# A routed expert layer: two expert tiles transposed ahead of the last routing, and the table operations spread over more tiles

**Profiler page.** The page is one execution under the profiler, slowest core; times in us unless marked ns, Lnnn a source line. Parts: engine busy times, 40 slices in busy tenths (PEclk is TensorE's granted clock), DMA queues, the critical chain, the costliest instruction groups (busy, mean ns, idle before and its releaser), DMA issues.

```text
span 882.4 us, 21305 instructions
## 1 busy us (share of the span) xinstructions
PE 741.0 (84%) x6322; PEld 643.2 (73%) x6322; DVE 676.2 (77%) x1837; ACT 475.4 (54%) x1199; POOL 282.7 (32%) x313
## 2 busy tenths in 40 slices
PE   3555788888885776897899999999999999998893
PEld 3555355555555765876889999999998999997682
DVE  6999699999963688776757777777776777775597
ACT  5995677777635675653334444444444444443253
POOL 8400000000000457777734544544422222223010
PEclk9999699999997676568999999999999999999796
DMA  9850444445616944459999999899999999893999
GB/s 270 223 162 1 130 148 152 165 142 175 172 64 237 227 133 145 128 152 292 254 278 280 267 264 263 266 264 261 269 254 335 323 260 273 262 262 116 353 319 200
DMA packets 156240, 192.82 MB, mean 219 GB/s; under 512 B 78235, under 2 KB 125262, under 8 KB 153036
## 3 DMA queue, kind: packets, MB, share of 16 engines
q1 hardware_dynamic: 127048, 109.40, 44.7%
q10 hardware_dynamic: 15448, 51.04, 17.4%
q0 software_dynamic: 13632, 31.03, 11.2%
HBM read 151.05 MB, written 40.34 MB: 217 GB/s over the span
## 4 chain that ended last, share of the span: by engine, by line
PE 60%; DVE 23%; issue 8%; DMA 3%; ACT 3%; SPq 2%; DVEq 0%; ACTq 0%; POOL 0%; POOLq 0%
PE PS L1296 21%; PE PS L1308 19%; DVE W L1357 8%; PE PS L1334 4%; DVE W L1388 3%; DVE W L1423 3%; PE PS L1090 3%; PE PS L1186 2%; PE PS L1201 2%; DMA R<-xs 2%; PE PS L1214 2%; PE PS L1110 2%; SPq L719 2%; PE PS L1054 1%; DVE st L1464 1%
## 5 line engine op out<-in xcount | busy, mean ns | idle before, releaser
L1296 PEld LDWEIGHTS PS<-R,W 128*128 128x128 f32 x1808 | 223.1, 195 | 17.2 <-DVE R L1640 11.9
L1296 PE MATMUL PS<-R,W 128*128 128x128 f32 x1808 | 225.1, 278 | 9.7 <-DVE R L1640 9.7
L992 ACT ACTIVATE R<-PS,b1T 128x128 f32<-128x128 f32 x350 | 102.9, 367 | 233.9 <-PE PS L1296 233.8
L1308 PE MATMUL PS<-W,R 128*128 x904 | 213.9, 380 | 0.0
L610 POOL DMA_INDIRECT ys<-W,R x113 | 109.7, 971 | 230.9 <-DVE W L1692 228.5
L1308 PEld LDWEIGHTS PS<-W,R 128*128 128x128 f32 x904 | 163.6, 191 | 17.4
L1357 DVE TENSOR_TENSOR W<-R,W 128x3136 bf16<-128x3136 bf16 (+1 forms) x104 | 157.2, 1571 | 0.7 <-PE PS L1070 0.7
L890 ACT ACTIVATE W<-PS 128x1024 f16<-128x1024 f32 x104 | 106.2, 1023 | 38.0 <-PE PS L1090 32.0
L603 POOL DMA_INDIRECT xs<-W,slot_i x98 | 101.8, 1039 | 75.0 <-DVE slot_i L1522 46.3
L1090 PE MATMUL PS<-W,table 114*128 114x512 f16 x208 | 66.3, 403 | 26.3 <-DVE W L1388 25.9
L595 POOL MEMSET R<- 128x261 f32 x1 | 0.3, 317 | 226.4 <-PEq L1132 226.4
(11 more groups left out here) (264 smaller groups left out, 1028.9 us busy)
## 6 DMA issues: line engine op xcount, KB each, us to landing
W<-in_L_ffn_w ACTq DMA_DIRECT2D x96, 512.0 KB, 5.0
W<-key_rows SPq DMA_DIRECT2D x26, 784.0 KB
W<-in_L_ffn_w SPq DMA_DIRECT2D x33, 512.0 KB, 8.5
R<-xs SPq DMA_DIRECT2D x113, 130.5 KB
W<-ys SPq DMA_DIRECT2D x4, 2048.0 KB, 13.0
R<-xs SPq DMA_DIRECT2D x224, 32.0 KB
XH<-in_x SPq DMA_DIRECT2D x6, 896.0 KB, 11.7
W<-xs SPq DMA_DIRECT2D x116, 32.0 KB
```

The costliest lines, as they stand in the source:

```text
L992: last = act.activation(HT3[:, u, j, :], up_out(u, j), ACT.Relu, bias=b1T[:, ds(e, 1), j])
L1296: last = nc.tensor.matmul(up_out(u, j), W1S[b][:, k, j * P:(j + 1) * P], XT3[:, u, k, :], start=(k == 0), stop=(k == 1))
L1308: last = nc.tensor.matmul(PS[:, 6 * u, 0:C], HT3[:, u, j, :], wt2(e * W2COLS, j), start=(j == 0), stop=(j == 3))
```

**Starting point.**

| | before |
|---|---|
| median of 3 runs | 892.42 us (891.14, 892.42, 905.38) |
| span of the profiled execution | 882.4 us |
| mean granted TensorE clock | 0.913 |
| TensorE matmuls busy | 741.0 us (84%) |
| VectorE busy | 676.2 us (77%) |
| ScalarE busy | 475.4 us (54%) |
| GpSimd busy | 282.7 us (32%) |
| up projections (L1296) | 397.9 to 809 us, 1808 matmuls |

**Task.**

```python
x = x + _L0_gnn_ref(_layernorm(x), edge_index, W1, b1, W2, b2)      # x: 6250 x 256
x = x + _L0_ffn_ref(_layernorm(x)[None], gate_w, gate_b, w1, b1, w2, b2, gamma, beta)[0]

# _L0_ffn_ref: H = 256, F = 512, E = 16, K = 2
gate_logits = x @ gate_w + gate_b
topk_vals, topk_idx = jax.lax.top_k(gate_logits, K)
topk_w = jax.nn.softmax(topk_vals, axis=-1)
h = jax.nn.relu(jnp.einsum('bsh,ehf->bsef', x, w1) + b1)
expert_out = jnp.einsum('bsef,efh->bseh', h, w2) + b2
sel = jnp.take_along_axis(expert_out, topk_idx[:, :, :, None], axis=2)
moe = jnp.sum(topk_w[..., None] * sel, axis=2)
y = x + moe
return (y - mean(y)) / jnp.sqrt(var(y) + EPS) * gamma + beta
```

**Modification.** On VectorE the transposes of tiles 0 and 1 both stand ahead of the last group's routing. On TensorE the last group's counting matmuls come after the up projection of tile 1, not of tile 0. The table operations a, b, c, d and e, which stood in tiles 1, 2, 3, 3 and 5, stand in tiles 2, 3, 4, 5 and 7, and TensorE's part in them moves from tile 4 to tile 6.

```diff
                 for t in range(MT):
                     up(t)
-                    if t == 0:
+                    if t == 1:
                         prefix(NDG - 1)
                     if t >= 1:
                         if t == SOON:
                             pe.wait_ge(tables_out, 4)
                         e_down, e_next = e_next, expert_of(mybir.EngineType.PE, t)
                         down(t - 1, e_down)
-                    if t == 4:
+                    if t == 6:
                         turn_tables()
                 down(MT - 1, e_next)
...
                 home_of(0)
                 home_of(1)
                 turn_x(0)
+                turn_x(1)
                 last_route()
                 dve.wait_ge(b2_in, 16)
                 share_of(0)
...
                     e = expert_of(mybir.EngineType.DVE, t)
-                    if t + 1 < MT:
+                    if t >= 1 and t + 1 < MT:
                         turn_x(t + 1)
                     if t >= SOLO:
                         relu(t, e)
...
                     if t >= 1:
                         weigh_out(t - 1)
                     base_of(t, e)
-                    if t == 1:
+                    if t == 2:
                         tables_a()
-                    elif t == 2:
+                    elif t == 3:
                         tables_b()
-                    elif t == 3:
+                    elif t == 4:
                         tables_c()
+                    elif t == 5:
                         tables_d()
-                    elif t == 5:
+                    elif t == 7:
                         tables_e()
                 weigh_out(MT - 1)
```

**Estimate beforehand.** TensorE was taken to set the pace from the first expert tile. About 1.2 us from the order and 0.8 us from the tables sum to 2 us, halved by tile 10's DMA wait to 1 us: 891.3 us, range 887.5 to 894.5 us.

**After the run.** Faster: a run takes 0.56% less time than it did.

| | before | after |
|---|---|---|
| median of 20 runs | 892.31 us (884.99 to 905.38) | 887.58 us (879.46 to 892.77) |
| ratio after to before, 95% interval | | 0.9944 [0.9919, 0.9969] |
| span of the profiled execution | 882.4 us | 886.3 us |
| mean granted TensorE clock, profiled execution | 0.913 | 0.909 |

The changed kernel is faster by 0.56%, 5.0 us by the ratio, with 2.8 to 7.2 us in the interval. The profiled execution of before was one of its quickest: its span is 882.4 us, while its median time is 892.31 us. So the spans of the two profiles say the opposite of the times, and stages are compared here from the start of tile 0's up projection, which came at 397.86 us before and at 400.60 us after.

A forecast was written before the change was run, and what follows sets the result against it.

The forecast's parts named there:

- the waits of TensorE for VectorE in the first tiles: At the start TensorE isn't saturated: tile 1 waits until 405.60 us for its transpose; later waits 1.92 and 2.20 us.
- the term of the spread tables: Table operations in early tiles: spreading removes no operation but gives VectorE slack, about 0.8 us of TensorE's 1.92 us wait.
- The order of the transposes: Tiles 0 to 2: tile 1's projection starts near 401.2 us; of 4.4 us taken away, about 1.2 us is left.
- the last placement 2.6 us later: VectorE's last routing: placement begins about 2.6 us later, behind the delayed counting matmuls; later VectorE work moves too.
- The wait for rows at tile 10: DMA wait at tile 10: queues as full as before, so it may take back half the 2 us, leaving 1 us.
- TensorE never waits later on: Full-clock steady state: TensorE never waits, so a microsecond won ahead of it is won at the end.
- The strongest way to slower: Last placement 3 us later, last group's scatters queue, loads from tile 13 on wait: 896 us; slower by over 2%: 0.02.

**Why the prediction was right or wrong.**

**The main cause.** The change took 887.58 us for 892.31 us, ratio 0.9944 [0.9919, 0.9969], and spreading the table operations makes the gain. With the tables alone spread, and the transposes and counting matmuls left as they were, the kernel took 886.22 us, ratio 0.9942 [0.9905, 0.9979], and in a second set of runs, with one wait at tile 1 filled by idle matmuls, 886.44 us, ratio 0.9953 [0.9920, 0.9986]. With the order of transposes and counting matmuls alone it took 889.67 us, ratio 0.9990 [0.9959, 1.0021]. Within the spreading it is most likely the parting of the third and the fourth block, c and d, that counts. With the whole change but these two back in one tile the kernel took 888.94 us, ratio 0.9996 [0.9963, 1.0028], although every block still came a tile later than before. This last step is less firm than the first: the intervals overlap, the two kernels were not run side by side, and its ratio close to 1 owes much to the kernel before, which took 889.77 us on that chip and 891.6 to 892.3 us on the others. What supports it is the whole set: the six sets of runs with c and d parted gave ratios of 0.9942 to 0.9958, the three sets of other variants with them in one tile 0.9963 to 0.9996.

**The direction was right.** The forecast was a small gain, and it said that the waits of TensorE for VectorE in the first tiles are what the change acts on. Both traces of the changed kernel show the gap between tiles 0 and 1 closed and the 1.92 us wait behind c and d replaced by shorter ones. That the gain comes out of the length of these waits, as the forecast had it, is not what the runs show.

**The step that failed: the term of the spread tables was mis-sized.** The forecast gave it "one more tile's slack", 0.8 us of the 1.92 us wait. The runs give the spread tables 5.2 us by the ratio 0.9942, or 4.2 us by 0.9953, five to six and a half times as much, and the intervals of both leave 1.2 us at least. Nor is it shorter waiting that pays: TensorE's waits behind the table blocks were 3.51 and 3.96 us together in the two traces of before, 3.50 and 2.99 us in those of the change, 3.24 and 3.60 us in those with the tables alone spread. The total came out at 1 us for a measured 5 us, and the median of 887.58 us lies at the very edge of the forecast range, 887.5 to 894.5 us.

**How those 4 to 5 us arise is open.** The waits alone don't hold them: from tile 2 to tile 7 the two traces of before took 22.35 and 22.77 us, those of the tables alone 21.94 and 22.30 us, those of the whole change 23.79 and 23.46 us. By tile 17 the two traces of the change were 1.3 us ahead of those of before in the mean (72.27 and 73.42 us for 74.40 and 73.90 us). The clock may hold the rest, but isn't shown to. Behind the wait for c and d the clock fell in one trace, where the wait was 1.91 us and the next projection took 3.67 us for 2.05 us at a granted clock of 0.57, and not in three others, where the wait was 1.92, 1.92 and 2.04 us. The shorter waits in its place (1.10 to 1.74 us) were never followed by a slow projection. The mean granted clock over the runs was 0.9151 for the change and 0.9122 for 81 runs of the kernel before; the other kernels with c and d in one tile lay at 0.9129 to 0.9134, those with them parted at 0.9151 to 0.9173. By estimate, a mean clock higher by 0.0029 over 887 us is 5 us less at the lower level (0.0029 x 2 x 887), and at most half of that, 2.6 us, of time. The direct test, idle matmuls in that one wait of the kernel before, gave 887.94 us with a ratio of 0.9963 [0.9921, 1.0006], which neither confirms nor refutes it; its mean clock is 0.9134 over all runs, and 0.9154 over the ten that the ratio takes, where the kernel before has 0.9128. The clock also differs between executions of one kernel: in the two traces of the change the projections of tiles 0 and 1 took 5.36 and 6.70 us together. The Trainium skill, page "TensorE: Matmul & The Clock Gate", Part 1 ("The HAM clock gate"), says that the same kernel shows different numbers of matmuls at the lower clock from run to run. These two traces agree with it.

**The order of the transposes: about right, with one thing missed.** The forecast took away 4.4 us ahead of tile 1 and gave 3.2 us back through the counting matmuls, 1.2 us net. The order alone gave 0.9 us by its ratio, with no change inside the interval. The forecast put the last placement 2.6 us later; counted from tile 0's start it was 1.5 and 2.8 us later in the two traces of the change than in the first of before. Tile 2's start gained 2.5 and 1.4 us. That the counting matmuls behind tile 1's projection give much of the lead back was right in the traces: put back between tiles 0 and 1, in the changed kernel, they ended 4.15 us after tile 0's start for 5.58 us, and tile 2 started after 8.63 us for 10.31 us. The median was 884.37 us for 888.32 us in the same rounds, though the ratios (0.9942 and 0.9956) don't part the two. What the forecast missed is where the slow projection goes. Before, it was tile 1's, 3.50 us behind a wait of 3.66 us; in the change TensorE waits 2.90 us ahead of tile 2, and the projection there takes 3.54 us for 1.95 us. With that wait filled by idle matmuls it took 2.05 us, and from tile 2 to tile 7 TensorE took 22.04 us for 23.79 and 23.46 us, but the kernel took 887.03 us, no measurable gain on the change.

**The wait for rows at tile 10 did not take the gain back, and was not what the change removed either.** The forecast let it take half of its 2 us, which is the second reason why the sum came out small. In the change's first trace it was gone, but a second trace of the kernel before shows 0.16 us where the first had 2.20 us, and with the order alone, where it shrank to 0.53 us, the time stayed at ratio 0.9990. Its length changes from execution to execution; in the traces of the change such waits, of 0.5 to 1.4 us, stand at tiles 11, 15 and 16. The forecast also took it that TensorE never waits later on, read from one trace: all eleven traces, that one too (0.90 us), have a wait of 0.86 to 3.22 us for VectorE's transpose between 669 and 678 us.

**The strongest way to slower did not come.** It was that the last group's scatters come late and hold up the loads from tile 13 on. GpSimd's scatters ran into the first sends of results with only 0.3 us between one and the next in the first traces of both kernels, the last of them 36.99 us after tile 0's start before and 36.25 us after, and tile 13 waited for nothing.

**What to carry to other kernels.**

When a chain of small operations on one engine shares a loop with a busy TensorE, try cutting it so that no single iteration carries two blocks, and judge the cut by times over many runs: here the sum of the waits in one trace was 3.51 us before and 3.50 us after, and the time fell by 5 us. Ask of each wait of TensorE not only how long it is, but also look at the clock behind it. Work moved ahead to fill a gap should not stand in front of the small matmuls that another engine's chain waits for.

**What the runs showed of the hardware.**

- From tile 3 on, in all eleven traces, no up projection behind a wait of at most 1.76 us took more than 2.05 us. Behind waits of 1.89 us and more it took 2.05 us in some cases (1.92 twice, 1.96, 2.02, 2.03, 2.04, 2.10, 2.16, 2.69 and 3.22 us of waiting) and 2.5 to 3.8 us in others (1.89, 1.91, 2.12, 2.16, 2.20, 2.27, 2.28, 2.42, 2.61, 3.10 and 3.64 us).
- Executions of the kernel before spread over 882 to 905 us on a single core, and the spread goes with the mean granted clock (correlation -0.71 over 81 runs of the kernel before and -0.72 over the 20 of the change). It was 0.926 in the change's quickest run (879.46 us) and 0.908 in its slowest (892.77 us). One profiled execution of each kernel put them in the wrong order by the spans, 882.4 us before and 886.3 us after, for a change that is 0.56% faster.
